# Attention scores by two row tiles of 64 rows, with half as many padded key copies and two pairs of score banks

## What was changed

The 128 rows of the score matmul are cut into two tiles of 64 rows, each with its own place in TensorE's rows and its own bank. Each needs 4 padded key copies of its 64 rows, so that both tiles together use 4 copies of 128 rows in place of 8. A unit's scores lie in two banks, half filled; two such pairs of banks replace three single banks, the transposes have two banks in place of three, and the small `rank` and `r` groups go to a bank of the other kind. The pairs that ScalarE exponentiates by itself are the first of each tile. The smaller copies leave room for 20 experts, in place of 10, to be loaded at the start.

```diff
+    RT = 2
+    RP = PAIRS // RT
+    RROWS = P // RT
...
-        EARLY = E - -(-KC * PAIRS * T // WE)
+        EARLY = E - -(-(KC * RP * T + 512) // WE)
...
-                group(("S", s), None, s % 3)
+                group(("S", s), None, RT * (s % 2), RT)
...
-                group(("T", s - T_LAG), "A", 3 + (s - T_LAG) % 3)
+                group(("T", s - T_LAG), "A", 4 + (s - T_LAG) % 2)
             for i in due("ranked", s):
-                group(("rank", i), None, (s + 1) % 3)
+                group(("rank", i), None, idle_sum(s))
             for i in due("scored", s):
-                group(("r", i), None, (s + 1) % 3)
+                group(("r", i), None, idle_sum(s))
...
+        def scores(s):
+            at = 512 * BANK_OF[("S", s)]
+            both = psum[:, at:at + RT * 512].rearrange("p (h c) -> p h c", h=RT)
+            return both[:, :, 0:RP * S].rearrange("p h (r k) -> p h r k", r=RP)
...
-                    ins = mm(ps(("S", s))[:, :].rearrange("p (r k) -> p r k", r=PAIRS), qpe[:, g, b].rearrange("p l s -> p (l s)"),
-                             kbd[:, g, :, b * S:(b + 1) * S], start=True, stop=True)
+                    for h in range(RT):
+                        rows = slice(RROWS * h, RROWS * (h + 1))
+                        ins = mm(scores(s)[:, h], qpe[rows, g, b].rearrange("p l s -> p (l s)"),
+                                 kbd[rows, g, :, b * S:(b + 1) * S], start=True, stop=True, tile_position=(RROWS * h, 0))
...
-            for r in range(PAIRS):
+            dve.wait_ge(*READ[("q", LINEAR_UNITS - 1)])
+            for r in range(RP):
                 v.tensor_scalar(kbd[:, KC - 1, r, :], kT[:, KC - 1, :], pairmask[:, r:r + 1], None, ALU.mult)
...
-            for r in range(ACT_SPREAD, PAIRS - PR):
-                spread_keys(r)
             for i in range(PR):
...
                 rope_products(("qx", i), i, *rot_q[i % 2])
-                ins = spread_keys(PAIRS - PR + i)
-            ins.then_inc(kbd_by_dve, 1)
+                if ACT_SPREAD + i < RP:
+                    ins = spread_keys(ACT_SPREAD + i)
+                if ACT_SPREAD + i == RP - 1:
+                    ins.then_inc(kbd_by_dve, 1)
...
+            link(g.tensor_tensor(pairmask[:, 0:RP], pairmask[:, 0:RP], pairmask[:, RP:2 * RP], ALU.add))
```

More of the change, by code:

```diff
@@ L54, in decoder_layer @@
     PR = TT // 2
-    ACT_SPREAD = KC
-    ACT_PAIRS = 2
+    ACT_SPREAD = 2
     UNITS = B * KC
@@ L81, in decoder_layer @@
         sem = lambda name: stack.enter_context(nc.semaphore(name))
-        bank = [stack.enter_context(nc.psum_tensor(f"bank{i}", [P, 512], F32)) for i in range(BANKS)]
+        psum = stack.enter_context(nc.psum_tensor("psum", [P, BANKS * 512], F32))
+        bank = [psum[:, 512 * i:512 * (i + 1)] for i in range(BANKS)]
         WE = KC * GU + D
@@ L89, in decoder_layer @@
         w2_s = experts_v[:, :, KC * GU:WE]
-        EARLY = E - -(-KC * PAIRS * T // WE)
+        EARLY = E - -(-(KC * RP * T + 512) // WE)
         LATE = (E - EARLY) // 2
         R1 = EARLY * WE
-        kbd = big[:, R1:R1 + KC * PAIRS * T].rearrange("p (g r t) -> p g r t", g=KC, r=PAIRS)
+        kbd = big[:, R1:R1 + KC * RP * T].rearrange("p (g r t) -> p g r t", g=KC, r=RP)
         r1 = lambda at, n: big[:, R1 + at:R1 + at + n]
@@ L161, in decoder_layer @@
         keep = sb("keep", [P, 512])
-        probs = [region_w[:, 512 * i:512 * i + 512] for i in range(4)] + [keep[:, :], r1(KC * PAIRS * T, 512)]
+        probs = [region_w[:, 512 * i:512 * i + 512] for i in range(4)] + [keep[:, :], r1(KC * RP * T, 512)]
         PROBS = len(probs)
@@ L245, in decoder_layer, with group @@
         final_mv, final_rstd, final_ready, stored = sem("final_mv"), sem("final_rstd"), sem("final_ready"), sem("stored")
-        GROUPS, BANK_OF = [], {}
+        GROUPS, BANK_OF, BANKS_OF = [], {}, {}
         DRAINS = {"A": [], "V": []}
-        def group(key, reader=None, where=None):
+        def group(key, reader=None, where=None, banks=1):
             BANK_OF[key] = where if where is not None else len(GROUPS) % BANKS
+            BANKS_OF[key] = range(BANK_OF[key], BANK_OF[key] + banks)
             GROUPS.append(key)
@@ L345, in decoder_layer @@
         for key in GROUPS:
-            PREV[key] = last.get(BANK_OF[key])
-            last[BANK_OF[key]] = key
+            PREV[key] = [last[n] for n in BANKS_OF[key] if n in last]
+            for n in BANKS_OF[key]:
+                last[n] = key
         seen = {"P": 0, "A": 0, "V": 0}
@@ L351, in ps @@
             return bank[BANK_OF[key]]
+        def scores(s):
+            at = 512 * BANK_OF[("S", s)]
+            both = psum[:, at:at + RT * 512].rearrange("p (h c) -> p h c", h=RT)
+            return both[:, :, 0:RP * S].rearrange("p h (r k) -> p h r k", r=RP)
         def acquire(pe, key):
-            if PREV[key] is not None:
-                pe.wait_ge(*READ[PREV[key]])
+            for earlier in dict.fromkeys(PREV[key]):
+                pe.wait_ge(*READ[earlier])
         def complete(ins, key):
@@ L893, in _ @@
                 rope_products(("qx", i), i, *rot_q[i % 2])
-                ins = spread_keys(PAIRS - PR + i)
-            ins.then_inc(kbd_by_dve, 1)
+                if ACT_SPREAD + i < RP:
+                    ins = spread_keys(ACT_SPREAD + i)
+                if ACT_SPREAD + i == RP - 1:
+                    ins.then_inc(kbd_by_dve, 1)
+            pairs_of = lambda a: a.rearrange("p (r k) -> p r k", r=PAIRS)
             def add_y(i):
@@ L946, in norm_x2 @@
                 normalise(t, res[:, t, :], rstd).then_inc(x2_ready, 1)
-            grid = lambda a: a.rearrange("p (r k) -> p r k", r=PAIRS)
+            grid = lambda a: a.rearrange("p (h r k) -> p h r k", h=RT, r=RP)
+            by_head = lambda a: a.rearrange("p (h r) -> p h r", h=RT)
             for s in range(UNITS + PV_LAG):
@@ L952, in _ @@
                     wait_full(dve, ("S", s))
-                    v.tensor_reduce(negmax[:, s % 4, :], grid(ps(("S", s))[:, :]), AX, ALU.max, negate=True).then_inc(scores_max, 1)
+                    v.tensor_reduce(by_head(negmax[:, s % 4, :]), scores(s), AX, ALU.max, negate=True).then_inc(scores_max, 1)
                 if 0 <= u < UNITS:
                     dve.wait_ge(*READ[("S", u)])
-                    v.tensor_reduce(ssum[:, u % PROBS, ACT_PAIRS:], grid(probs[u % PROBS])[:, ACT_PAIRS:, :], AX, ALU.add)\
+                    v.tensor_reduce(by_head(ssum[:, u % PROBS, :])[:, :, 1:], grid(probs[u % PROBS])[:, :, 1:, :], AX, ALU.add)\
                         .then_inc(sums_done, 1)
@@ L961, in _ @@
                         dve.wait_ge(bank_full, FULL[("T", s - PROBS)])
-                    v.tensor_tensor(grid(probs[s % PROBS])[:, ACT_PAIRS:, :], grid(ps(("S", s))[:, :])[:, ACT_PAIRS:, :],
-                                    negmax[:, s % 4, ACT_PAIRS:].unsqueeze(2).to_broadcast([P, PAIRS - ACT_PAIRS, S]),
+                    v.tensor_tensor(grid(probs[s % PROBS])[:, :, 1:, :], scores(s)[:, :, 1:, :],
+                                    by_head(negmax[:, s % 4, :])[:, :, 1:].unsqueeze(3).to_broadcast([P, RT, RP - 1, S]),
                                     ALU.add).then_inc(shifted, 1)
@@ L969, in _ @@
                     dve.wait_ge(rinv_ready, u + 1)
-                    v.tensor_tensor(grid(probs[u % PROBS]), grid(probs[u % PROBS]),
+                    v.tensor_tensor(pairs_of(probs[u % PROBS]), pairs_of(probs[u % PROBS]),
                                     sinv[:, u % PROBS, :].unsqueeze(2).to_broadcast([P, PAIRS, S]), ALU.mult)\
@@ L1192, in _ @@
                     act.wait_ge(shifted, s + 1)
[L1193 to L1197, removed]
+                    for h in range(RT):
+                        r = h * RP
+                        a.activation(probs[s % PROBS][:, r * S:(r + 1) * S], scores(s)[:, h, 0, :], ACT.Exp,
+                                     bias=negmax[:, s % 4, r:r + 1], accum_out=ssum[:, s % PROBS, r:r + 1])
+                    rest = probs[s % PROBS].rearrange("p (h c) -> p h c", h=RT)[:, :, S:]
                     drained(a.activation(rest, rest, ACT.Exp), ("S", s), "A")
```

## What the kernel has to compute

```python
x = layernorm(x + linear_attention(x))
q = rope((x @ Wq).reshape(b, n, 32, 8), pos)
k, v = split(ctx @ Wkv)                      # k also by rope
logits = einsum('bqhd,bkhd->bhqk', q, k) / sqrt(8)
w = softmax(logits)
attn = einsum('bhqk,bkhd->bqhd', w, v)
x = layernorm(x + attn @ Wout + bout)
x = layernorm(x + experts(rmsnorm(x)) + shared(rmsnorm(x)))
```

## Baseline

| | before |
|---|---|
| time, median of 3 runs | 325.4 us (323.46 to 325.41) |
| span of the profiled execution | 321.0 us |
| PE, DVE, ACT, POOL busy over the span | 84%, 68%, 49%, 54% |
| 80 to 100 us: PE, DVE, ACT busy | 20.00, 18.24, 15.91 us |
| 110 to 120 us: PE, DVE, ACT busy | 9.72, 9.69, 7.57 us |
| chain that ended last, by engine | PE 55%, DVE 18%, POOL 10% |
| chain, by line: expert matmuls L707, scatters L1322, scores L604 | 18%, 8%, 6% |

### Profiler output for the unedited kernel

The page is one execution under the profiler, slowest core; times in us unless marked ns, Lnnn a source line. Parts: engine busy times, 40 slices in busy tenths (PEclk is TensorE's granted clock), DMA queues, the critical chain, the costliest instruction groups (busy, mean ns, idle before and its releaser), DMA issues.

```text
span 321.0 us, 6381 instructions
## 1 busy us (share of the span) xinstructions
PE 270.3 (84%) x1759; PEld 195.9 (61%) x1760; DVE 219.0 (68%) x668; ACT 158.4 (49%) x502; POOL 171.9 (54%) x212
## 2 busy tenths in 40 slices
PE   4799998879999895979698599999999999990830
PEld 4654486725565563656246388888888888860620
DVE  1587498969989899896189236666666666660680
ACT  2412188688887864863240145555555555520040
POOL 8500004686556437777778116666665655662780
PEclk9999999999999999999799789999999999995785
DMA  8999990000000000299995515544444444302951
GB/s 228 331 348 285 195 173 7 0 0 3 0 4 2 2 0 16 63 358 329 279 329 206 146 41 144 153 134 130 134 130 116 139 137 116 82 0 95 354 166 43
DMA packets 41767, 43.48 MB, mean 135 GB/s; under 512 B 5475, under 2 KB 39567, under 8 KB 41744
## 3 DMA queue, kind: packets, MB, share of 16 engines
q1 hardware_dynamic: 37184, 34.75, 40.2%
q0 software_dynamic: 4560, 8.44, 7.9%
HBM read 29.47 MB, written 17.76 MB: 147 GB/s over the span
## 4 chain that ended last, share of the span: by engine, by line
PE 55%; DVE 18%; POOL 10%; issue 6%; DMA 5%; ACT 2%; SPq 1%; POOLq 0%; DVEq 0%
PE bank L707 18%; PE bank L721 9%; POOL sorted_rows L1322 8%; PE bank L604 6%; PE bank L694 4%; PE bank L497 4%; PE bank L615 2%; PE bank L545 2%; PE bank L714 2%; PE bank L634 2%; DVE negmax L953 2%; DMA region_q<-in_ctx_dram 2%; DVE ssum L956 2%; DVE big L860 2%; DVE res L1084 1%
## 5 line engine op out<-in xcount | busy, mean ns | idle before, releaser
L1355 POOL DMA_INDIRECT routed_rows<-region_w,dest x63 | 62.0, 984 | 51.9 <-issue 33.5
L707 PE MATMUL bank<-big,region_q 128*128 x252 | 66.5, 388 | 0.4 <-ACT region_q L1224 0.4
L707 PEld LDWEIGHTS bank<-big,region_q 128*128 128x128 f32 x252 | 48.7, 194 | 7.4 <-issue 0.8
L1224 ACT ACTIVATE region_q<-bank,nw 128x128 f32<-128x128 f32 x126 | 39.3, 364 | 14.3 <-PE bank L694 14.1
L1046 DVE TENSOR_TENSOR region_q<-bank,region_q 128x128 f32<-128x128 f32 x63 | 18.4, 291 | 38.3 <-ACT region_q L1228 38.3
L1228 ACT ACTIVATE region_q<-bank 128x128 f32<-128x128 f32 x63 | 17.5, 277 | 50.3 <-PE bank L707 50.3
L721 PE MATMUL bank<-big,region_q 128*128 x126 | 37.8, 382 | 0.0
L1322 POOL DMA_INDIRECT sorted_rows<-region_v,row_i x32 | 32.8, 1026 | 8.7 <-issue 8.7
L604 PE MATMUL bank<-big,region_q 128*128 128x512 f32 x64 | 35.4, 640 | 2.5 <-ACT region_w L1198 1.3
L1335 POOL TENSOR_TENSOR region_w<-region_w,sinv 128x512 f32<-128x512 f32 x20 | 20.9, 1043 | 19.9 <-DVE sinv L967 19.8
L1056 DVE TENSOR_SCALAR region_w<-bank,region_q 128x256 f32<-128x256 f32 x63 | 30.1, 477 | 0.0
(11 more groups left out here) (207 smaller groups left out, 540.9 us busy)
## 6 DMA issues: line engine op xcount, KB each, us to landing
big<-in_L_ffn_w_dram SPq DMA_DIRECT2D x6, 1408.0 KB, 19.4
region_q<-sorted_rows SPq DMA_DIRECT2D x63, 129.0 KB, 2.1
sorted_rows<-fill SPq DMA_DIRECT2D x1, 4128.0 KB, 32.6
big<-routed_rows SPq DMA_DIRECT2D x8, 512.0 KB, 7.3
big<-in_L_ffn_w_dram SPq DMA_DIRECT2D x3, 1280.0 KB, 12.5
res<-in_x_dram SPq DMA_DIRECT2D x2, 512.0 KB, 4.7
out_dram<-res SPq DMA_DIRECT2D x8, 128.0 KB, 2.1
routed_rows<-region_w,dest POOLq DMA_INDIRECT x63, 2.3
```

The lines of the kernel that those rows point to most:

```text
L707: ins = mm(bank[2 + i % 2][:, 0:GU], xe_T[i % 2][:, c, :], big[:, c * GU:][:, bass.ds(at, GU)], start=(c == 0), stop=(c == KC - 1))
L1224: ins = a.activation(xe_T[i % 2][:, c, :], bank[i % 2][:, c * P:(c + 1) * P], ACT.Copy, scale=nw[:, c:c + 1])
L1355: g.indirect_dma_start(routed_rows[:, :], bass.IndirectOffsetOnAxis(ap=dest[:, i:i + 1], axis=0), y_e[i], None, bounds_check=last_row, oob ...
```

## Forecast, written ahead of the run

TensorE was taken to pace attention's first half, VectorE close behind and full in the second. Terms 1.4 + 0.4 + 0.5 + 0.5 - 1.1 = 1.7 us less gave 323.7 us, range 319.5 to 328.

## Measured

Change in run time: +1.2%.

The changed kernel takes 327.39 us (median of 4 runs, 327.23 to 330.28), against 324.74 us for the kernel before beside it (4 runs). The ratio is 1.0123, with a 95% interval of 1.0074 to 1.0172: slower by some 4 us, although the two medians lie only 2.65 us apart. Ratios and percentages in this text are those of the fast runs as recorded, and can differ by some tenths of a percent from the quotient of two medians. The profiled execution has a span of 325.5 us, against 321.0 us.

What follows compares the result with a forecast made beforehand.

Steps and rivals of the forecast that it cites:

- The two tiles run at once: Attention's first half: both row tiles running together halve 0.86 us of score streaming, so TensorE needs some 1.45 us a unit.
- the price of a slower time, tiles one after the other: Attention: scores keep 1.16 us, 1.99 us a unit, 0.12 us on 30 units, 329 us; any slower result had chance 0.19.
- 1.77 us a unit from the two-pair cycle: Attention's first half: two score pairs give a 3.5 us cycle for two units, no slack for ScalarE's other copies.
- 0.1 us gained on about 14 units: Attention's first half: the shorter unit was to save 1.4 us in all.
- VectorE's floor: Attention's first half: with TensorE at some 1.45 us, VectorE would set about 1.72 us a unit.
- 0.5 us from the front: Ahead of attention: four key copies fewer save VectorE 2.7 us, but the output projection lets only 0.5 us arrive.
- 0.4 us from the first scores: Start of attention: a gain of 0.4 us on the first scores.
- 0.5 us gained: Attention's second half, where VectorE is full: a counted gain of 0.5 us.
- 1.1 us lost to tighter banks: Attention's second half: a counted loss of 1.1 us to the tighter banks.
- The early loads: Start of the kernel: 10 experts more, about 3.9 MB, some 12 us of transfers that nothing waits for.
- Attention's end goes straight to the kernel's end: After attention: GpSimd's scatters follow in an unbroken chain, so what attention gives back goes straight to the end.

## Afterwards

### Why the prediction was wrong

The forecast was 323.7 us, a gain of 1.7 us, with 319.5 to 328; the kernels ran at a ratio of 1.0123, slower by some 4 us. The range held the 327.39 us by its width alone; the direction was wrong.

The main cause is waits of TensorE for banks that ScalarE empties late, which the change brought in two places.

First, the scores have two places in place of three, and each pair of banks comes back only after ScalarE's last exponential. That cost most while the stage filled: from VectorE's maximum of unit 0 to that of unit 7 (attention has 32 units) it took 14.58 us in place of 10.50. The kernel before, given two score banks in place of three and nothing else of the change but the small groups out of the way, took 14.19 us there. With nothing altered in the changed kernel but an earlier hand-back, these units took 12.95 us, the units up to the 16th became faster too (14.72 us in place of 16.11), and the kernel was 0.32% above the one before in place of 1.23%.

Second, the router's small groups lie in an output bank that ScalarE empties late. With nothing altered but another bank for them, the second half (from unit 16 to unit 31) took 42.37 us in place of 45.14, and the kernel was 0.37% above. Both cures together made it 0.57% faster than before (interval 0.26 to 0.87%).

TensorE's clock made the waits dearer. It fell from 2.4 to 1.2 GHz after TensorE had stood idle for 2.63 us at the start of the stage. Work that nothing reads kept it at 2.4 GHz in the first five units, with the pairs handed back as late: units 0 to 7 took 12.66 us, and the ratio was 1.0055, though its interval (1.0017 to 1.0094) overlaps that of the change.

Point by point:

- The two tiles run at once, and TensorE is no longer what sets a unit. Right: the scores took 0.70 us in place of 1.12, and the price of a slower time, tiles one after the other, did not come due. The 1.99 us a unit that the forecast worked out for that case is what the kernel before took with two score banks: 1.96 and 2.0 us by turns.
- 1.77 us a unit from the two-pair cycle, 0.1 us gained on about 14 units. Right where it applied: 1.79 us from unit 7 to unit 16, 0.75 us gained in 9 units. With the early hand-back it was 1.64 us in the mean, less than the 1.72 us that the forecast took for VectorE's floor.
- 0.5 us from the front and 0.4 us from the first scores. Mis-sized on the good side: the first maximum came 1.46 us sooner, at 65.37 us. Of the nine kernels profiled with the change, eight had it between 65.10 and 65.70 us and one at 67.03, later than the 66.83 us before, so the gain is not in every execution.
- The start of the stage. This step failed: the forecast took the cycle of two pairs as a steady rate from the first unit on and put the filling of the stage, and the clock, at nothing. But five units run before the first transposes, TensorE has nothing but scores to do there, and ScalarE is still copying queries, until 67.33 us. With both pairs full TensorE stood idle for 2.63 us; the clock went from 1.00 to 0.50 until about 79 us, and unit 7 came 2.6 us later than before, although unit 0 had come 1.46 us sooner. With unread work in those units and the same two pairs the clock stayed at 1.00 and units 2 to 7 took 8.82 us in place of 10.82. With that work and both cures, units 0 to 7 still took 1.6 us more than before. The late third unit goes with that, as only two units fit into two pairs; no run gave the changed kernel a third pair, so this part is read from the trace and not tested.
- The second half: 0.5 us gained, 1.1 us lost to tighter banks. This step failed too: 3.7 us were lost, most of them for a reason that the forecast did not name. Up to unit 22 0.4 us were gained (14.23 us in place of 14.66), much as forecast. In the kernel before with two score banks the second half took 41.77 us against 41.46, so tighter score banks cost 0.3 us there and not 1.1. But the move of the router's groups stood in the diff and had no term in the sum. It cost 2.8 us: waits of 1.2 and 1.7 us on TensorE, and a fall of the clock behind the first that went away with it. The last three units lost 1.4 us more, at the low clock; that the clock is the cause there is not shown.
- The early loads cost nothing in sight: from the last maximum to the landing of the last scatter it was 43.45 us, against 43.90. The transposes' two banks in place of three were not tested by themselves; they were still there in the kernel with both cures, which was faster than the one before.
- Attention's end goes straight to the kernel's end. Right: 5.55 us at the last maximum, 5.1 us at the landing of the last scatter, 4.5 us in the span.

The Trainium skill, "TensorEngine Tiling (Array Packing)", section "Gotcha 1: PSUM Pressure", says that row tiling adds to the pressure on PSUM, as different row tiles write to different banks. This kernel bears it out: each unit takes two banks, and the scores went from three places to two. The price was there, not in the matmul: in the kernel before, two places in place of three cost 1.75% by themselves.

### What to carry to other kernels

Where a change takes banks from a ring (a set of banks used in turn), write down for each group that changes its bank who must empty the new one, and where that engine's own order puts the emptying: here a small group in a bank that had just been finished stopped two engines, for 1.2 and 1.1 us. Hand a bank back after its last read, not after the last work on what was read. And work out the first units of a stage by themselves: here the ring of two kept 1.79 us a unit in the steady state, but left TensorE idle while the stage filled, and the low clock behind that cost another 2.0 us.

### What was not expected of the hardware

- Matmuls that nothing reads made a kernel faster: with six 128x512 blocks in the first five units the low clock from 69 to 79 us was gone, and 2.0 us with it. Added to the kernel with both cures, they took the median from 322.99 to 321.65 us. But the same kind of work later, ahead of a transpose, ran into the low clock itself (4.58 us for eight instructions, against 3.60 us where the clock was at 1.00) and held VectorE up by 3.88 us.
- The clock fell with all the work of the score matmul in place, too: in the kernel before with two score banks it went to 0.50 at 75 us, behind a wait of 1.72 us.
- In the changed kernel the clock fell where the longest wait on one matmul was 2.63 us, with TensorE busy for 0.62 us of the three from 66 to 69 us; in the kernel before TensorE was busy for 1.13 and 1.76 us in the two stretches from 123 to 129 us, with one wait of 3.11 us, and the clock stayed at 1.00.
- Two tiles of 64 rows and 256 columns gave their scores to a waiting VectorE 0.75 us after their start (82.77 to 83.52 in the changed kernel), one matmul of 128 rows and 512 columns 1.16 us after (83.83 to 84.99 in the kernel before with two banks).
